# The last tile of a product network, worked off as two units of 64 batches

## The chip, the cores and the metric

One core of one Trainium2 chip runs the kernel. The metric is the device time in microseconds, median of several runs; lower is better. The kernel before takes 552.67 us (three runs, 552.6 to 552.82).

## The reference

A batch of 2048 rows has 26 features each. Every feature looks up one embedding of 64 floats in its own table. The reference then computes

```
emb   = tables[arange(26), inputs]              # 2048 x 26 x 64
lz    = emb.reshape(B, 26*64) @ lin_w + lin_b   # 2048 x 256
delta = einsum('bfe,of->boe', emb, inner_w)     # 2048 x 256 x 64
lp    = sqrt(sum(delta * delta, axis=-1))       # 2048 x 256
h     = relu(concat([lz, lp]) @ w1 + b1)        # 2048 x 32
out   = sigmoid(h @ w2 + b2)                    # 2048 x 1
```

All of it is float32. The squared length of delta is a quadratic form of the 26 x 26 Gram matrix of a row's embeddings, and that is how the kernel computes it: it never makes delta.

## The kernel before

The batch is cut into 16 tiles of 128 rows. Each tile goes through the same stages, and buffers that a tile uses (`emb`, `xt`, `diag`, `pairs`) exist twice, chosen by the tile's number modulo 2.

**Gather (POOL, L191 to L203).** 26 indirect DMAs per tile, each of which fetches 128 embeddings of 64 floats. A partition of `emb` is one of 64 batches of one half of the features; the second dimension of the row index, `h`, picks the first or the second 64 batches of the tile. The 13 chunks `c` are signalled in four blocks of 4, 4, 4 and 1 chunks. From the third tile on POOL first waits until the tile two before has been turned.

**Turn (PE, L248 to L256).** One transpose per chunk makes `turned`: 128 partitions are the 64 embedding elements of the first 64 batches and those of the second 64. There are two `turned` banks; ACT copies blocks 0 and 2 to `xt` (L337 to L341), DVE blocks 1 and 3. A block waits for the copy of the block two before it.

**Gram products (PE, L264 to L277).** Eight steps per tile, each of four float32 matmuls that fill one of three `gram` banks. A matmul takes four batches at once: 64 rows of the array, 128 weight columns, 104 moving columns. Odd steps use the lower 64 partitions of `xt`, even steps the upper ones, because `h = step % 2`. Only the 26 x 26 blocks on the diagonal are wanted: ACT empties the banks of even steps and DVE those of odd steps, four copies per step (`keep_diagonal`, L309). A step waits for the emptying of the bank three steps before.

**Linear part (PE, L278 to L282).** 52 matmuls of 64 rows, 32 weight columns and 64 moving columns, again on the two row halves in turn, with `fold` (the product of `lin_w` and `w1`, made once).

**Relay (SP, L168 to L176).** When both engines have emptied the tile's last banks, four DMAs put the 26 partitions of `diag` onto the 104 partitions of `pairs`.

**Quadratic form and head (PE L284 to L302, DVE L416 to L427, ACT L347 to L351).** 14 matmuls of 104 rows, 128 weight columns and 128 moving columns into `sums`; DVE clamps them (`square`), ACT takes the square root (`lp`), PE adds four small matmuls to `head`, DVE makes `hid`, and PE makes one column of the result. After the last tile ACT takes the sigmoid and SP stores it.

PE works a tile off completely, its head included, before it turns the next one. Each float32 matmul shows in the profile as two records, each transpose as one.

**Prelude.** SP loads the first tile's indices, then `inner_w`, then 30 further index loads (L157 to L159), then `lin_sb` and five small tensors; DVE turns the indices of tiles 1 to 15 into row numbers (L379, L380) ahead of the copies that PE's first matmuls wait for (L383 to L390).

Of the kernel before, what the change touches and what calls it, by code (L numbers as in the profile page):

```python
# [5 lines left out]
def product_network_kernel(  # L6
# [11 lines left out]
):  # L18

# [17 lines left out]
    P = 128  # L37
# [16 lines left out]
    HALF_F = BANK // HID  # L54

# [6 lines left out]
    with ctx:  # L62
# [88 lines left out]

        @block.sync
        def _(sp):
            load_indices(sp, 0, slice(0, 1), idx_loaded[0])
            sp.wait_ge(pads_zero, 1)
            sp.dma_start(inner_sb[:, :, 0:F], inner_w.rearrange("(p h) f -> p h f", h=OH)).then_inc(inner_loaded, 16)
            for t in range(1, TILES):  # L157
                load_indices(sp, 0, slice(t, t + 1), idx_loaded[1])
                load_indices(sp, 1, slice(t, t + 1), idx_loaded[1])  # L159
            sp.dma_start(lin_sb[:, :, :], lin_dram).then_inc(lin_loaded, 16)  # L160
            sp.dma_start(w1_sb[:, :, :].rearrange("p (c h) n -> p c h n", h=OH),
                         w1.rearrange("(c p h) n -> p c h n", p=P, h=OH)).then_inc(small_loaded, 16)
            sp.dma_start(lin_b_sb[:, :], lin_b.rearrange("(p h) -> p h", h=OH)).then_inc(small_loaded, 16)
            sp.dma_start(b1_sb[:, :], b1.rearrange("(p o) -> p o", o=1)).then_inc(small_loaded, 16)
            sp.dma_start(w2_sb[0:HID, :], w2).then_inc(small_loaded, 16)
            sp.dma_start(w2_sb[HID:HID + 1, :], b2.rearrange("(p o) -> p o", o=1)).then_inc(small_loaded, 16)

            for t in range(TILES):  # L168
                s = t % BUF
                sp.wait_ge(diag_kept[0], (t + 1) * STEPS // 2)  # L170
                sp.wait_ge(diag_kept[1], (t + 1) * STEPS // 2)
                if t >= BUF:
                    sp.wait_ge(square_done, t - BUF + 1)
                for l in range(L):
                    sp.dma_start(pairs[s][l * F:(l + 1) * F, :, :],  # L175
                                 diag[s][0:F, l * Q:(l + 1) * Q, :]).then_inc(relaid[s], 16)  # L176
            sp.wait_ge(sig_ready, 1)
            sp.dma_start(out_dram, y_sig[:, :]).then_inc(out_stored, 16)
            sp.wait_ge(out_stored, 16)

        @block.gpsimd
        def _(pool):
# [8 lines left out]
            for t in range(TILES):  # L191
                s = t % BUF
                if t < 2:
                    pool.wait_ge(rows_ready, t + 1)
                if t >= BUF:
                    pool.wait_ge(tile_turned, (t - BUF + 1) * NB)
                for k, chunks in enumerate(BLOCKS):
                    for c in chunks:
                        for h in range(2):
                            nc.gpsimd.indirect_dma_start(  # L200
                                emb[s][:, c, h, :], None, table_rows,
                                bass.IndirectOffsetOnAxis(ap=idx_row[:, t, h, c:c + 1], axis=0)
                            ).then_inc(gathered[s][k], 16)  # L203

        @block.tensor
        def _(pe):
# [39 lines left out]
            for t in range(TILES):  # L246
                s, use = t % BUF, t // BUF
                for k, chunks in enumerate(BLOCKS):  # L248
                    n = t * NB + k
                    pe.wait_ge(gathered[s][k], (use + 1) * len(chunks) * 2 * 16)  # L250
                    if n >= 2:
                        pe.wait_ge(xt_kept[k % 2], t * NB // 2 + k // 2)
# [5 lines left out]
                pe.wait_ge(xt_kept[0], (t + 1) * NB // 2)  # L258
                pe.wait_ge(xt_kept[1], (t + 1) * NB // 2)
                if t == 0:  # L260
                    pe.wait_ge(pads_zero, 2)
                    pe.wait_ge(fold_kept[0], 1)
                    pe.wait_ge(fold_kept[1], 1)
                for step in range(STEPS):  # L264
                    n = t * STEPS + step
                    h = step % 2
                    rows = slice(h * E, (h + 1) * E)
                    if n >= GRAMS:
                        m = n - GRAMS
                        pe.wait_ge(diag_kept[m % 2], m // 2 + 1)  # L270
                    for g in range(GROUPS):
                        b0 = step // 2 * STEP_B + g * QUAD
# [5 lines left out]
                for f in range(F):  # L278
                    for h in range(2):
                        rows = slice(h * E, (h + 1) * E)  # L280
# [3 lines left out]
                pe.wait_ge(relaid[s], (use + 1) * L * 16)  # L284
                if t == 0:
                    pe.wait_ge(ww_ready, Q)
                    pe.wait_ge(bias_ready, 1)
# [5 lines left out]
                pe.wait_ge(lp_ready, t + 1)  # L293
                for h in range(2):
                    for oh in range(OH):
                        last = nc.tensor.matmul(head[h][0:HID, 0:HB], w1_sb[:, OH + oh, :],  # L296
                                                lp[:, oh, h * HB:(h + 1) * HB],
                                                start=False, stop=(oh == OH - 1))
                last.then_inc(hid_done, 1)
                pe.wait_ge(hid_ready, t + 1)  # L300
                nc.tensor.matmul(sums[:, y_col + t:y_col + t + 1], hid[:, :], w2_sb[:, :],  # L301
                                 start=True, stop=True).then_inc(y_done, 1)  # L302

        def keep_turned(copy, s, k):
            chunks = BLOCKS[k]
            dst = xt[s][:, :, 0:F].rearrange("p b (u c) -> p c u b", u=2)[:, chunks[0]:chunks[0] + len(chunks), :, :]
            return copy(dst, turned[k % 2][:, 0:len(chunks) * P].rearrange("p (c u b) -> p c u b", u=2, b=HB))  # L307

        def keep_diagonal(copy, s, n):  # L309
            step = n % STEPS  # L310
            first = step % 2 * HB + step // 2 * STEP_B
            for j in range(QUAD):
# [15 lines left out]
        def _(act):  # L328
            load_indices(act, 1, slice(0, 1), idx_loaded[0])
            act.wait_ge(outer_turned, 1)  # L330
# [6 lines left out]
            for t in range(TILES):  # L337
                s = t % BUF
                for k in range(0, NB, 2):
                    act.wait_ge(tile_turned, t * NB + k + 1)  # L340
                    keep_turned(nc.scalar.copy, s, k).then_inc(xt_kept[0], 1)  # L341
                if t >= BUF:
                    act.wait_ge(relaid[s], t // BUF * L * 16)
                for step in range(0, STEPS, 2):
                    act.wait_ge(gram_done, t * STEPS + step + 1)
                    keep_diagonal(nc.scalar.copy, s, t * STEPS + step).then_inc(diag_kept[0], 1)
                act.wait_ge(square_kept, t + 1)  # L347
                if t > 0:
                    act.wait_ge(hid_done, t)
                nc.scalar.activation(lp[:, :, :].rearrange("p h b -> p (h b)"),  # L350
                                     square[:, :, :].rearrange("p h b -> p (h b)"), ACT.Sqrt).then_inc(lp_ready, 1)  # L351
            act.wait_ge(y_done, TILES)
# [3 lines left out]
        def _(dve):  # L356
# [22 lines left out]
            dve.wait_ge(idx_loaded[1], 2 * 16 * (TILES - 1))  # L379
            rows_of(slice(1, TILES), 1)  # L380
# [9 lines left out]
            last.then_inc(inner_spread, 1)  # L390
            dve.wait_ge(outer_kept, 1)
# [14 lines left out]
            for t in range(TILES):  # L406
                s = t % BUF
                for k in range(1, NB, 2):
                    dve.wait_ge(tile_turned, t * NB + k + 1)
                    keep_turned(nc.vector.tensor_copy, s, k).then_inc(xt_kept[1], 1)  # L410
                if t >= BUF:
                    dve.wait_ge(relaid[s], t // BUF * L * 16)
                for step in range(1, STEPS, 2):
                    dve.wait_ge(gram_done, t * STEPS + step + 1)
                    keep_diagonal(nc.vector.tensor_copy, s, t * STEPS + step).then_inc(diag_kept[1], 1)
                dve.wait_ge(square_done, t + 1)  # L416
                if t > 0:
                    dve.wait_ge(lp_ready, t)
                nc.vector.tensor_scalar(square[:, :, :].rearrange("p h b -> p (h b)"), sums[:, 0:OH * P], 0.0, None,  # L419
                                        ALU.max).then_inc(square_kept, 1)  # L420
                dve.wait_ge(hid_done, t + 1)
                if t > 0:
                    dve.wait_ge(y_done, t)
                for h in range(2):
                    last = nc.vector.tensor_scalar(hid[0:HID, h * HB:(h + 1) * HB], head[h][0:HID, 0:HB],  # L425
                                                   hid_bias[:, :], 0.0, ALU.add, ALU.max)
                last.then_inc(hid_ready, 1)  # L427

# [25 lines left out]
```

## Time and profile before

| | |
|---|---|
| median of 3 runs | 552.67 us |
| the profiled execution | 552.48 us |
| its span, first to last instruction | 550.7 us |
| PE busy | 418.7 us (76%) |
| POOL busy | 393.9 us (72%) |
| DVE, ACT busy | 135.1 us, 134.2 us (25%, 24%) |

"Idle before" in a row is the time that the engine stood still ahead of these instructions, and after the arrow stands what ended it. "issue" means that the profile shows no other engine or DMA that was waited for.

### The profile page before, as it was taken

Reading aid. Unit: us, or ns where it says so; the run is one execution under the profiler, and the core shown is the slowest. Engines: PE = TensorE matmul, PEld = TensorE weight load, DVE = VectorE, ACT = ScalarE, POOL = GpSimd, SP = SyncE. Lnnn points to the kernel's source line nnn. Section 1 sums busy time; section 2 is a strip of 40 time slices with the busy share of each in tenths; the row PEclk is TensorE's granted clock in tenths of the full one; section 3 lists DMA queues with packets and bytes.
Section 4 is the critical chain, followed back from the end, with each engine's and each line's share of the span. In section 5 each row is a group of like instructions: output and inputs, shape, how many; then the busy total and the mean of one; then the engine's idle time right before and its main releaser. Section 6 shows DMA issues by size and latency. Waiting matters only on the chain.

```text
span 550.7 us, 8733 instructions
## 1 busy us (share of the span) xinstructions
PE 418.7 (76%) x3654; PEld 386.7 (70%) x3654; DVE 135.1 (25%) x373; ACT 134.2 (24%) x324; POOL 393.9 (72%) x424
## 2 busy tenths in 40 slices
PE   0089996889797888796786959868696875949587
PEld 0059895879696777795685849768595865849576
DVE  1240132313130414141211314021131411213131
ACT  0020142314130505141302213031231412113141
POOL 6777777777777777777777777777777777777700
PEclk9999999655857677968565665757656595676758
DMA  2532222222222222222232222213222121222201
GB/s 25 99 90 27 26 41 41 55 27 29 54 34 48 28 55 27 55 33 50 27 55 27 55 26 27 55 27 55 26 55 27 26 55 27 55 27 48 34 5 29
DMA packets 23065, 22.20 MB, mean 40 GB/s; under 512 B 13042, under 2 KB 14706, under 8 KB 23026
## 3 DMA queue, kind: packets, MB, share of 16 engines
q0 software_dynamic: 13312, 13.66, 19.0%
q1 hardware_dynamic: 9570, 7.98, 5.3%
q8 instruction: 29, 0.48, 0.4%
q14 instruction: 10, 0.08, 0.0%
q10 hardware_dynamic: 144, 0.01, 0.0%
HBM read 15.64 MB, written 0.01 MB: 28 GB/s over the span
## 4 chain that ended last, share of the span: by engine, by line
POOL 71%; issue 23%; PE 3%; DMA 1%; SPq 0%; DVE 0%; POOLq 0%; ACT 0%; DVEq 0%
POOL emb L200 71%; PE gram L273 2%; PE sums L290 1%; DMA emb<-in_L_rec_tables_dram,idx_row 0%; DMA idx_raw<-in_r_inputs_dram 0%; DMA pairs<-diag 0%; SPq L175 0%; POOLq L62 0%; DVE diag L313 0%; PE head L296 0%; PE turned L254 0%; DVE square L419 0%; ACT lp L350 0%; PE sums L301 0%; DVE hid L425 0%
## 5 line engine op out<-in xcount | busy, mean ns | idle before, releaser
L200 POOL DMA_INDIRECT emb<-in_L_rec_tables_dram,idx_row x416 | 392.9, 945 | 128.7 <-issue 126.5
L273 PE MATMUL gram<-xt 64*128 64x104 f32 x1024 | 156.4, 419 | 12.3 <-ACT xt L307 6.5
L273 PEld LDWEIGHTS gram<-xt 64*128 64x128 f32 x1024 | 151.7, 312 | 17.3 <-ACT xt L307 8.2
L313 DVE COPY diag<-gram 26x104 f32<-26x104 f32 x256 | 85.4, 334 | 99.5 <-PE gram L273 96.9
L313 ACT COPY diag<-gram 26x104 f32<-26x104 f32 x256 | 85.5, 334 | 90.6 <-PE gram L273 88.3
L281 PE MATMUL head<-xt,fold 64*32 64x64 f32 x1664 | 94.6, 284 | 0.0
L281 PEld LDWEIGHTS head<-xt,fold 64*32 64x32 f32 x1664 | 90.3, 136 | 2.9 <-issue 2.9
L290 PE MATMUL sums<-pairs,ww 104*128 104x128 f32 x448 | 70.9, 332 | 19.4 <-DMA pairs<-diag 19.4
L290 PEld LDWEIGHTS sums<-pairs,ww 104*128 104x128 f32 x448 | 67.8, 243 | 23.7 <-DMA pairs<-diag 23.7
L254 PE MATMUL turned<-ident,emb 128*128 128x128 f32 x208 | 47.6, 383 | 44.4 <-DMA emb<-in_L_rec_tables_dram,idx_row 40.6
L254 PEld LDWEIGHTS turned<-ident,emb 128*128 128x128 f32 x208 | 33.7, 192 | 54.3 <-DMA emb<-in_L_rec_tables_dram,idx_row 47.5
L307 ACT COPY xt<-turned 128x512 f32<-128x512 f32 x32 | 32.8, 1025 | 82.2 <-PE turned L254 82.2
L350 ACT ACTIVATE lp<-square 128x256 f32<-128x256 f32 x16 | 6.7, 416 | 184.0 <-DVE square L419 184.0
L419 DVE TENSOR_SCALAR square<-sums 128x256 f32<-128x256 f32 x16 | 6.8, 425 | 161.7 <-PE sums L290 161.7
L307 DVE COPY xt<-turned 128x512 f32<-128x512 f32 (+1 forms) x32 | 22.4, 699 | 81.9 <-PE turned L254 81.9
L241 PEld LDWEIGHTS head<-w_sb,linT 128*128 128x128 f32 x104 | 22.3, 333 | 0.0
L296 PE MATMUL head<-lp,w_sb 128*32 128x64 f32 x128 | 10.6, 228 | 15.4 <-ACT lp L350 15.4
L241 PE MATMUL head<-w_sb,linT 128*128 128x32 f32 x104 | 22.2, 400 | 0.0
L210 PE MATMUL gram<-ident,inner_rows 128*104 128x128 f32 x2 | 0.6, 424 | 27.4 <-DVE inner_cols L387 27.4
L296 PEld LDWEIGHTS head<-lp,w_sb 128*32 128x32 f32 x128 | 7.9, 113 | 18.6 <-ACT lp L350 18.6
L210 PEld LDWEIGHTS gram<-ident,inner_rows 128*104 128x104 f32 x2 | 0.3, 184 | 27.3 <-issue 27.3
L301 PE MATMUL sums<-w_sb,hid 33*128 33x1 f32 x32 | 7.1, 289 | 8.9 <-DVE hid L425 8.9
(35 smaller groups left out, 55.8 us busy)
## 6 DMA issues: line engine op xcount, KB each, us to landing
emb<-in_L_rec_tables_dram,idx_row POOLq DMA_INDIRECT x416, 2.7
pairs<-diag SPq DMA_DIRECT2D x64, 91.0 KB
lin_sb<-in_L_rec_lin_w_dram SPq DMA_DIRECT2D x1, 1664.0 KB
idx_raw<-in_r_inputs_dram SPq DMA_DIRECT2D x31, 6.5 KB, 2.2
w_sb<-in_L_rec_w_dram SPq DMA_DIRECT2D x1, 64.0 KB
inner_sb<-in_L_rec_inner_w_dram SPq DMA_DIRECT2D x1, 26.0 KB, 2.4
idx_raw<-in_r_inputs_dram ACTq DMA_DIRECT2D x1, 6.5 KB, 2.5
lin_b_sb<-in_L_rec_lin_b_dram SPq DMA_DIRECT2D x1, 1.0 KB
```

Of the source, the lines that this page charges most:

```text
L200: nc.gpsimd.indirect_dma_start(emb[s][:, c, h, :], None, table_rows, bass.IndirectOffsetOnAxis(ap=idx_row[:, t, h, c:c + 1], axis=0)).then ...
L241: last = nc.tensor.matmul(head[bk][:, col * HID:(col + 1) * HID], linT[:, f, oh, :, :].rearrange("p r e -> p (r e)"), w1_sb[:, oh, :], sta ...
L254: last = nc.tensor.transpose(turned[k % 2][:, i * P:(i + 1) * P], emb[s][:, c, :, :].rearrange("p h e -> p (h e)"), ident[:, :])
L273: last = nc.tensor.matmul(gram[n % GRAMS][:, g * K:(g + 1) * K], xt[s][rows, b0:b0 + QUAD, :].rearrange("p b f -> p (b f)"), xt[s][rows, b ...
L281: nc.tensor.matmul(head[h][0:HID, 0:HB], fold[rows, f, :], xt[s][rows, :, f], start=(f == 0), stop=False)
L290: last = nc.tensor.matmul(sums[:, oh * P:(oh + 1) * P], ww[:, q, oh, :], pairs[s][:, q, :], start=(q == 0), stop=(q == Q - 1))
L296: last = nc.tensor.matmul(head[h][0:HID, 0:HB], w1_sb[:, OH + oh, :], lp[:, oh, h * HB:(h + 1) * HB], start=False, stop=(oh == OH - 1))
L301: nc.tensor.matmul(sums[:, y_col + t:y_col + t + 1], hid[:, :], w2_sb[:, :], start=True, stop=True).then_inc(y_done, 1)
L307: return copy(dst, turned[k % 2][:, 0:len(chunks) * P].rearrange("p (c u b) -> p c u b", u=2, b=HB))
L313: last = copy(diag[s][0:F, 0:F, first + j:first + STEP_B:QUAD].rearrange("p f g -> p g f"), gram[n % GRAMS][j * SLOTS:j * SLOTS + F, 0:GRO ...
L350: nc.scalar.activation(lp[:, :, :].rearrange("p h b -> p (h b)"), square[:, :, :].rearrange("p h b -> p (h b)"), ACT.Sqrt).then_inc(lp_rea ...
L419: nc.vector.tensor_scalar(square[:, :, :].rearrange("p h b -> p (h b)"), sums[:, 0:OH * P], 0.0, None, ALU.max).then_inc(square_kept, 1)
```

## The change

Work is now listed in 17 units. Units 0 to 14 are tiles 0 to 14 as before. Tile 15 becomes unit 15 (its first 64 batches) and unit 16 (its second 64 batches). A unit of one half gathers 13 indirect DMAs instead of 26, turns them onto 64 partitions instead of 128, has four gram steps, all on the lower 64 partitions, 26 linear matmuls, a relay and a quadratic form over 64 batches instead of 128, and its own head. PE turns block 0 of unit 16 between the products and the head of unit 15, and blocks 1 to 3 after that head. In unit 16 each gram bank is emptied by both engines, two copies each, and two of the four relay DMAs are issued by ACT.

In the prelude the 30 index loads become four, issued behind `lin_sb`; five small loads go to ACT's queue; DVE makes the row numbers of tiles 1 to 15 behind the copies for PE.

```diff
+    UNITS = [(t, (0, 1)) for t in range(TILES - 1)] + [(TILES - 1, (0,)), (TILES - 1, (1,))]
+    FINAL = len(UNITS) - 1
+    FIRST_STEP = [sum(STEPS // 2 * len(halves) for _, halves in UNITS[:u]) for u in range(len(UNITS) + 1)]
...
+        def relay(eng, u, l):
+            s, n = u % BUF, len(UNITS[u][1]) * HB
+            return eng.dma_start(pairs[s][l * F:(l + 1) * F, :, 0:n], diag[s][0:F, l * Q:(l + 1) * Q, 0:n])
...
-            for t in range(1, TILES):
-                load_indices(sp, 0, slice(t, t + 1), idx_loaded[1])
-                load_indices(sp, 1, slice(t, t + 1), idx_loaded[1])
             sp.dma_start(lin_sb[:, :, :], lin_dram).then_inc(lin_loaded, 16)
...
+            for fh in range(2):
+                for h in range(2):
+                    sp.dma_start(idx_raw[fh * HB:(fh + 1) * HB, 1:, h, :],
+                                 idx_dram[:, 1:, h, fh * FH:(fh + 1) * FH]).then_inc(idx_loaded[1], 16)
+
+            for u in range(FINAL):
+                sp.wait_ge(diag_kept[0], FIRST_STEP[u + 1] // 2)
+                sp.wait_ge(diag_kept[1], FIRST_STEP[u + 1] // 2)
+                if u >= BUF:
+                    sp.wait_ge(square_done, u - BUF + 1)
                 for l in range(L):
...
+                    relay(sp, u, l).then_inc(relaid[u % BUF], 16)
+            sp.wait_ge(diag_kept[0], FINAL_KEPT)
+            sp.wait_ge(diag_kept[1], FINAL_KEPT)
+            sp.wait_ge(square_done, FINAL - BUF + 1)
+            for l in range(L // 2):
+                relay(sp, FINAL, l).then_inc(relaid[FINAL % BUF], 16)
...
+            for u, (t, halves) in enumerate(UNITS):
+                s = u % BUF
...
+                if u >= BUF:
+                    pool.wait_ge(tile_turned, (u - BUF + 1) * NB)
                 for k, chunks in enumerate(BLOCKS):
                     for c in chunks:
-                        for h in range(2):
+                        for i, h in enumerate(halves):
...
-                    for i, c in enumerate(chunks):
-                        last = nc.tensor.transpose(turned[k % 2][:, i * P:(i + 1) * P],
-                                                   emb[s][:, c, :, :].rearrange("p h e -> p (h e)"), ident[:, :])
+                    for i, c in enumerate(BLOCKS[k]):
+                        last = nc.tensor.transpose(turned[k % 2][0:nh * E, i * P:(i + 1) * P],
+                                                   emb[s][:, c, 0:nh, :].rearrange("p h e -> p (h e)"), ident[:, :])
...
+                for step in range(STEPS // 2 * nh):
+                    n = FIRST_STEP[u] + step
+                    h = step % nh
                     rows = slice(h * E, (h + 1) * E)
...
-                        last = nc.tensor.matmul(sums[:, oh * P:(oh + 1) * P], ww[:, q, oh, :], pairs[s][:, q, :],
+                        last = nc.tensor.matmul(sums[:, oh * P:oh * P + n], ww[:, q, oh, :], pairs[s][:, q, 0:n],
                                                 start=(q == 0), stop=(q == Q - 1))
...
+            for u in range(FINAL):
+                turn(u, range(NB))
+                products(u)
+                if u == FINAL - 1:
+                    turn(FINAL, range(1))
+                finish(u)
+            turn(FINAL, range(1, NB))
+            products(FINAL)
+            finish(FINAL)
...
+            for step in range(STEPS // 2):
+                act.wait_ge(gram_done, FIRST_STEP[FINAL] + step + 1)
+                keep_diagonal(nc.scalar.copy, FINAL, step, range(0, 2)).then_inc(diag_kept[0], 1)
+            act.wait_ge(diag_kept[0], FINAL_KEPT)
+            act.wait_ge(diag_kept[1], FINAL_KEPT)
+            act.wait_ge(square_done, FINAL - BUF + 1)
+            for l in range(L // 2, L):
+                relay(act, FINAL, l).then_inc(relaid[FINAL % BUF], 16)
+            root(FINAL)
...
-            dve.wait_ge(idx_loaded[1], 2 * 16 * (TILES - 1))
-            rows_of(slice(1, TILES), 1)
             dve.wait_ge(inner_loaded, 16)
...
             last.then_inc(inner_spread, 1)
+            dve.wait_ge(idx_loaded[1], 4 * 16)
+            rows_of(slice(1, TILES), 1)
```

DVE empties the other two blocks of each bank of unit 16, `range(2, QUAD)`, and `square`, `lp` and `hid` of a half unit are 64 batches wide.

## Rows read from the trace of the kernel before

**Rows 1.** The page's chain that ended last, shares of the span by engine.

```profile
POOL 71%; issue 23%; PE 3%; DMA 1%; SPq 0%; DVE 0%; POOLq 0%; ACT 0%; DVEq 0%
```

**Rows 2.** Waits (us, times, longest) of POOL; the page's DMA issues (count, landing us).

```profile
POOL emb L200 <- issue: 126.5, 415, 0.3
...
emb<-in_L_rec_tables_dram,idx_row POOLq DMA_INDIRECT x416, 2.7
```

**Rows 3.** Timeline (start us, us, engine ...) of tile 15 up to its products.

```profile
519.10 1.44 PE L254 MATMUL turned<-ident,emb 128*128 128x128 f32 x8
522.61 0.94 POOL L200 DMA_INDIRECT emb<-in_L_rec_tables_dram,idx_row  x1 [0.31 <-issue]
525.35 0.48 PE L254 MATMUL turned<-ident,emb 128*128 128x128 f32 x1 [1.42 <-DMA emb<-in_L_rec_tables_dram,idx_row]
526.34 10.05 PE L273 MATMUL gram<-xt 64*128 64x104 f32 x64 [0.51 <-issue]
528.43 1.39 ACT L313 COPY diag<-gram 26x104 f32<-26x104 f32 x4 [3.44 <-PE gram L273]
```

**Rows 4.** Timeline of tile 14: its last transpose, and its quadratic form.

```profile
493.00 0.48 PE L254 MATMUL turned<-ident,emb 128*128 128x128 f32 x1 [1.46 <-DMA emb<-in_L_rec_tables_dram,idx_row]
511.61 5.02 PE L290 MATMUL sums<-pairs,ww 104*128 104x128 f32 x28 [1.73 <-DMA pairs<-diag]
```

**Rows 5.** The chain in order of time, 537 to 551: start us, us, what.

```profile
537.47 0.35 DVE diag L313
540.24 2.35 DMA pairs<-diag
542.64 3.41 PE sums L290 x28
548.18 0.39 PE sums L301 x2
```

**Rows 6.** Timeline: turns that waited for no gather, and the products behind them.

```profile
147.29 1.68 PE L254 MATMUL turned<-ident,emb 128*128 128x128 f32 x8
151.53 0.75 PE L273 MATMUL gram<-xt 64*128 64x104 f32 x2 [0.89 <-ACT xt L307]
206.29 1.09 PE L254 MATMUL turned<-ident,emb 128*128 128x128 f32 x8
209.90 1.42 PE L273 MATMUL gram<-xt 64*128 64x104 f32 x14 [0.99 <-ACT xt L307]
```

**Rows 7.** Windows of L273: stretch, length, PE and PEld busy (records), clock, DMA.

```profile
526.45:527.20 0.75, 0.75 (x4) 0.75 (x5) 0.50 0.00 0
527.50:528.50 1.00, 1.00 (x11) 1.00 (x11) 0.50 0.00 0
```

**Rows 8.** Windows of L290, then of L281, then of L241.

```profile
110.00:116.50 6.50, 6.34 (x28) 6.05 (x28) 0.51 0.20 27
537.00:539.00 2.00, 2.00 (x42) 2.00 (x40) 0.50 0.00 0
41.00:50.00 9.00, 8.97 (x43) 9.00 (x44) 1.00 0.20 28
```

**Rows 9.** Windows of all engines: PE, PEld, DVE, ACT, POOL busy, clock, DMA, GB/s.

```profile
526.30:536.30 10.00, 9.96 (x64) 9.82 (x64) 3.98 (x12) 4.86 (x15) 0.00 (x0) 0.50 0.01 2
540.20:542.20 2.00, 2.00 (x38) 1.76 (x34) 0.00 (x0) 0.00 (x0) 0.00 (x0) 1.00 0.51 120
```

**Rows 10.** Timeline of the prelude: loads issued by SP, and DVE's and PE's first waits.

```profile
2.44 19.47 SPq L149 DMA_DIRECT2D idx_raw<-in_r_inputs_dram  x30
21.96 0.60 SPq L160 DMA_DIRECT2D lin_sb<-in_L_rec_lin_w_dram  x1
23.65 1.69 SPq L163 DMA_DIRECT2D lin_b_sb<-in_L_rec_lin_b_dram  x1
27.37 0.64 PE L210 MATMUL gram<-ident,inner_rows 128*104 128x128 f32 x2 [27.37 <-DVE inner_cols L387]
33.29 1.98 PE L234 MATMUL turned<-ident,lin_sb 128*128 128x128 f32 x8
```

More of the change, by code:

```diff
@@ L244, in _, with turn @@
             last.then_inc(fold_done, 1)
[L246 to L250, printed above, removed]
+            def turn(u, blocks):
+                s, nh = u % BUF, len(UNITS[u][1])
+                for k in blocks:
+                    n = u * NB + k
+                    pe.wait_ge(gathered[s][k], landed(u, k))
@@ L256, in _, with products @@
                     last.then_inc(tile_turned, 1)
[L258 to L266, printed above, removed]
+            def products(u):
+                s, nh = u % BUF, len(UNITS[u][1])
+                pe.wait_ge(xt_kept[0], (u + 1) * NB // 2)
+                pe.wait_ge(xt_kept[1], (u + 1) * NB // 2)
+                for step in range(STEPS // 2 * nh):
+                    n = FIRST_STEP[u] + step
+                    h = step % nh
@@ L301, in _ @@
[L301 to L312, printed above, removed]
+                pe.wait_ge(hid_ready, u + 1)
@@ new lines, in finish @@
+                nc.tensor.matmul(sums[halves[0] * HB:halves[0] * HB + n, y_col + t:y_col + t + 1], hid[:, 0:n],
+                                 w2_sb[:, :], start=True, stop=True).then_inc(y_done, 1)
+            pe.wait_ge(pads_zero, 2)
+            pe.wait_ge(fold_kept[0], 1)
+            pe.wait_ge(fold_kept[1], 1)
+            pe.wait_ge(ww_ready, Q)
+            pe.wait_ge(bias_ready, 1)
+            for u in range(FINAL):
[4 more added lines that the diff above has]
+                finish(u)
@@ new lines, in _, with keep_turned, keep_diagonal @@
+            turn(FINAL, range(1, NB))
+            products(FINAL)
+            finish(FINAL)
+        def keep_turned(copy, u, k):
+            s, nh, chunks = u % BUF, len(UNITS[u][1]), BLOCKS[k]
+            dst = xt[s][0:nh * E, :, 0:F].rearrange("p b (u c) -> p c u b", u=2)
+            return copy(dst[:, chunks[0]:chunks[0] + len(chunks), :, :],
+                        turned[k % 2][0:nh * E, 0:len(chunks) * P].rearrange("p (c u b) -> p c u b", u=2, b=HB))
+        def keep_diagonal(copy, u, step, quads):
+            s, nh = u % BUF, len(UNITS[u][1])
+            n = FIRST_STEP[u] + step
+            first = step % nh * HB + step // nh * STEP_B
+            for j in quads:
@@ new lines, in _ @@
+            for u in range(FINAL):
+                for k in range(0, NB, 2):
+                    turned_block(u, k)
+                if u >= BUF:
+                    act.wait_ge(relaid[u % BUF], u // BUF * L * 16)
+                for step in range(0, FIRST_STEP[u + 1] - FIRST_STEP[u], 2):
+                    act.wait_ge(gram_done, FIRST_STEP[u] + step + 1)
+                    keep_diagonal(nc.scalar.copy, u, step, range(QUAD)).then_inc(diag_kept[0], 1)
+                if u == FINAL - 1:
+                    turned_block(FINAL, 0)
+                root(u)
@@ L353, in _ @@
+            root(FINAL)
+            act.wait_ge(y_done, FINAL + 1)
             nc.scalar.activation(y_sig[:, :], sums[:, y_col:y_col + TILES], ACT.Sigmoid).then_inc(sig_ready, 1)
@@ L405, in _, with keep_squares @@
             dve.wait_ge(bias_ready, 1)
[L406 to L419, printed above, removed]
-                                        ALU.max).then_inc(square_kept, 1)
[L421 to L425, printed above, removed]
+            def keep_squares(u):
+                n = len(UNITS[u][1]) * HB
+                dve.wait_ge(square_done, u + 1)
+                if u > 0:
+                    dve.wait_ge(lp_ready, u)
+                nc.vector.tensor_scalar(square[:, :, 0:n],
+                                        sums[:, 0:OH * P].rearrange("p (h b) -> p h b", h=OH)[:, :, 0:n], 0.0, None,
+                                        ALU.max).then_inc(square_kept, 1)
```

109 lines of the change are left out of this document (60 added, 49 removed).

## The prediction

> **What bounds the kernel now.** I read the chain that ended last first. POOL's indirect DMAs and the gaps between them are 94% of it [rows 1], and POOL never waited for another engine after its first DMA: 415 gaps of 0.30 us that end by "issue" [rows 2]. So the span is 416 gathers at 0.94 + 0.30, some 1.25 us, ahead of them 522.6 - 415 x 1.25 = 4 us, behind them a tail. The last gather is issued at 522.61 and its data is turned at 525.35 [rows 3]. From there to 550.7 is 25.3 us, and only this tail can be shortened.
>
> Then I read the timeline of the last tile for what PE does before that. PE turns the first blocks of tile 15 at 519.10 [rows 3], though the first blocks had landed before: with 1.25 us per gather, tile 15's first 13 gathers are issued by 522.61 - 12 x 1.25 = 507.6 and have landed 2.7 us later [rows 2], at 510. PE was busy with tile 14, whose last transpose could only start at 493.00, when its own gather landed [rows 4]. From there tile 14 needs 26 us until PE is free. This is what decides the case: a tile's latency on PE (26 us) is nearly as long as a tile's gather (26 x 1.25 = 32.5 us), so there are only 32.5 - 26 = 6.4 us of slack on PE between tile 14 and tile 15's last chunk. The change fills them with a second full latency.
>
> **The prelude.** Index loads move behind lin_sb on SP. Unit 1 needs its row numbers when POOL has issued unit 0, at 4.1 + 26 x 1.25 = 36.6 us. In the kernel before, lin_sb was issued at 21.96, and PE had it by 33.29 at the latest [rows 10], so it takes at most 11.4 us; issued at about 2.4 it has landed by 13.8. The 30 old index loads, the same 3840 pieces, took 19.47 us to issue and, taken like a gather, 2.7 more to land; even if the four new ones need all of that behind lin_sb, they are there by 36.0. In time by 0.6 us at worst, and by some 20 us if four issues cost like four. I take 0. If they were late, POOL's whole chain would shift by the excess, one for one. PE's first matmul, at 27.37 because DVE's copies stood behind the index wait [rows 10], moves forward by up to 20 us. That gives nothing: PE starts tile 14's last transpose when the gather lands either way [rows 4]. ACT's five loads (1.7 us for the dearest [rows 10]) end long before ACT's first copy. Value 0, bounds 0 and 0.
>
> **What the halves remove.** Gathers: 13 + 13 for 26, the same 416, at the same pace; POOL's wait for the turn of tile 14 (done at 493.5) stands ahead of unit 16's first gather at 507.6, so it costs nothing. Unit 14's work does not change, so PE is free for unit 15 at 519.1 as before (tile 14's quadratic form took 5.02 us [rows 4]; at the best clock 3.41, so 517.5 at the earliest).
>
> **Unit 15 on PE.** All its data is there. Twelve steps of the new chain follow.
>
> (a) Turn, four blocks, no gather waited for: 151.53 - 147.29 = 4.24 us mostly at the low clock, 209.90 - 206.29 = 3.61 us at the high one [rows 6]. A transpose of 64 instead of 128 partitions still streams 128 columns of the identity, so no gain. I take 4.2: 523.3.
>
> (b) Gram products. Half the steps, but not half the time. While only one step runs, its records come every 0.75 / 3.5, some 213 ns, at clock 0.50; as soon as a second step runs on the other 64 rows, there are 11 records in 1.00 us, 91 ns [rows 7]. The two row halves work at the same time. Both half units put all four steps on the lower rows. So 4 x 8 = 32 records x 0.2135 = 6.83 us, and 0.38 until the last can be emptied (first step: 528.43 - 526.34 = 2.09 = 8 x 0.2135 + 0.38 [rows 3]): 7.2 us, against 10.05 + 0.4 for 64 records. Bounds: 3.8 at the high clock, 7.2 at the low. The full tile's whole gram stage ran at 0.50 [rows 9]; with half of the array's rows in use I see nothing that would raise it. 7.2: 530.5.
>
> The Trainium skill, "TensorE: Matmul & The Clock Gate", section "Part 3: Packing small matmuls", says that a weight load overlaps a running matmul only when it targets other rows of the array. By that rule a lone half would pay load and matmul one after the other; with 213 ns for each, (b) and (h) would be 13.7 + 0.4 us each and the time some 582. The trace does not agree: in the lone step of [rows 7] loads and matmuls both fill all of the 0.75 us. I give it no chance of its own.
>
> (c) Last emptying: four copies, 1.38 + 0.05: 531.9. (d) Relay: from the end of DVE's last copy at 537.82 to the quadratic form at 542.64, 4.8 us [rows 5]: 536.7. It is four issues of 0.79 and a landing of 2.35. Bytes are halved but pieces shrink from 3584 B to 256 B; SP's issues cost 0.60 to 1.69 us in the prelude [rows 10], so bounds 4.0 and 8. I take the relay's own 4.8. Beside it lie 52 linear records and block 0 of unit 16. The records come every 48 to 55 ns on two halves [rows 8]; on one half between that and double, 2.9 to 5.7 us, from 530.1; with 1.1 for the block PE is through at 534.1 to 536.9. Hidden, just.
>
> (e) Quadratic form, 28 records. Moving columns are halved, weight columns stay 128. With 128 weight columns and only 32 moving ones, L241 ran 43 records in 9.00 us, 209 ns each, no faster than the gram records with 104 [rows 8]. So the weights set the pace and I take no gain: 3.41 at the high clock [rows 5], 6.34 at the low one [rows 8], 5.02 where the clock rises in it [rows 4]. Should the halved columns count after all, 1.7 at best. In the last tile 1.00 was reached in the linear stage, after 13.9 us of uninterrupted work [rows 9]; here the stretch is short and ends in a wait for the relay. I take 5.0: 541.7.
>
> The same skill page, section "LDWEIGHTS (loading the stationary operand)", has the load cost go by the weights' columns and not by the rows. By it the halved batches save nothing here, and the trace agrees (209 ns at 32 moving columns).
>
> (f) Clamp, root, head, hid, result: 542.64 + 3.41 = 546.05 to 548.18 + 0.39 = 548.57, 2.5 us [rows 5]; everything is half as wide and one hid instruction is gone, I take 1.9 (bounds 1.7, 2.6): 543.6.
>
> **Unit 16.** Its gathers landed at about 525.3, 18 us before PE comes. (g) Blocks 1 to 3: first transposes, copy, transposes of block 2, copy, as in (a) less one block: 3.0 (2.6 to 3.6): 546.6. (h) Products, as (b), 7.2 (3.8 to 7.2): 553.8. Emptying by both engines (0.7 per step) is hidden under PE in all steps but the last. (i) Last emptying by halves: 0.75 instead of 1.43: 554.5. (j) Relay on two queues: two issues fewer in line, 0.79 + 0.03 + 2.35 + 0.04 = 3.2: 557.7; the linear stage, 2.9 to 5.7 from 553.4, could last until 559.1, which is the upper bound. (k) Quadratic form 5.0 (1.7 to 6.3): 562.7. (l) From its end to the end of the span: 546.05 to 550.7, 4.65; less the 0.6 of (f): 4.0: 566.7.
>
> **The sum.** 519.1 + 4.2 + 7.2 + 1.4 + 4.8 + 5.0 + 1.9 + 3.0 + 7.2 + 0.75 + 3.2 + 5.0 + 4.0 = 566.7 us of span, against 550.7. With the 1.8 us around the span (552.48 - 550.7) it is 568.5. The profiled execution is 0.2 us from the median, so this stands beside 552.67: slower by 15.8 us, 2.9%. What the change saves is small: 0.7 in (i), 1.6 in (j), 0.6 in (f) and (l) each, 7.2 of waiting for the last gathers. What it adds is a second relay (4.8), a second quadratic form (5.0), a second head (1.9), a second turn (3.0), and some 4 us for gram stages on one half of the array.
>
> **Rivals.** *High clock.* The same chain with 1.00 granted in most of it. 3.6 + 3.8 + 1.4 + 4.8 + 3.4 + 1.9 + 2.6 + 3.8 + 0.75 + 3.2 + 3.4 + 4.0 = 36.7, so 555.8 of span and 557.6 in time; 1.6 less if tile 14 is done at 517.5, 3.4 less if (e) and (k) halve: 552.6 at the very least. For it: the last tile's own quadratic form ran at 1.00. Against: the whole gram stage of the full tile, with twice the rows at work, was granted 0.50 [rows 9]. Mixed forms lie between 558 and 568.
>
> *Dear pieces.* The relay's 256 B pieces cost SP and ACT 1.0 to 1.7 us an issue instead of 0.79, four times and twice in line: 1.3 to 5.5 us more, 570 to 574. For it: lin_b_sb, 8 bytes a partition, took 1.69 us to issue; against: lin_sb, the largest load, took 0.60 [rows 10].
>
> *The cover works.* Unit 15 is off PE before unit 16's last chunk lands, so only a half-size tail stands behind 525.35: 0.5 + 0.5 for the last block, 7.2 + 0.75 + 3.2 + 5.0 + 4.0 = 21.1, span 546.5, time 548.3, faster by 4.4. It decides where PE is free for unit 15 more than its 25 us (a to f) ahead of 525.4, at about 501. The row says 519.1, and tile 14 cannot be done by 501 as its last transpose starts at 493.00 [rows 4]. It could only come if tile 14's stages shrank by 18 us. *The change does nothing to the end* needs the same in part.
>
> **Chances and range.** The forecast with mixed clocks, 564 to 573: 0.70. High clock, 554 to 564: 0.17. Dear pieces, above 570: 0.09. The cover works: 0.03. No difference: 0.01. A time to within 0.2%, about 1.1 us, can't be told from no change here. Slower 0.96, same 0.01, faster 0.03. The range 559 to 573 leaves out the fastest clocks and the dearest pieces.
>
> **What would show it.** In the profile after: 416 gathers in one unbroken chain to about 523.5; PE's turn of unit 15 at 517.5 to 519.5; gram records of a half unit about 213 ns apart (107 if the clock is high); two quadratic forms of 28 records, neither under 3 us; POOL's share of the last chain much smaller, as the chain now runs from tile 14's gathers over PE. I am wrong if unit 15's quadratic form ends before 530, if the gram stages take under 5 us, or if POOL shows a gap near 36 us.

## The result, and the profile after

The changed kernel takes 573.82 us (median of four runs, 573.2 to 575.8) against 552.63 us for the kernel before in the same session. The ratio is 1.0389, 95% interval 1.0364 to 1.0414: 21 us slower. On another chip the same kernel took 572.44 us (six runs, 568.65 to 573.74), ratio 1.0351 (1.0328 to 1.0375). The forecast was 568.5 us with a range of 559 to 573, so the sign was right and the size too small; the first median lies 0.8 us outside the range, the second 0.6 us inside it. The kernel before repeats within 0.8 us; the changed one spreads over 5 us and more, which is itself a finding; where the spread arises is read below.

The page of the changed kernel, first the chain that ended last by engine, then POOL's waits:

```profile
POOL 64%; issue 21%; PE 11%; DMA 2%; DVE 1%; ACT 1%; SPq 0%; DVEq 0%
...
POOL emb L213 <- issue: 126.5, 415, 0.3
```

POOL still gathers without a break (its row is that of [rows 2], to the tenth), but the chain leaves it earlier: PE's share has grown from 3% [rows 1] to 11%, POOL and its gaps fell from 94% to 85%. Here is PE's timeline from tile 14's quadratic form on. It comes from the second session's execution (span 571.4 us), because there unit 15 starts at 519.10, the very time of [rows 3], so that every later difference belongs to the new chain. Even gram steps use partitions 0 to 63 of `xt`, odd ones 64 to 127, and a half unit has all its steps on 0 to 63. Columns: start us, us, engine, line, operation, shapes, count, idle before and what ended it.

```profile
511.62 5.02 PE L304 MATMUL sums<-pairs,ww 104*128 104x128 f32 x28 [1.86 <-DMA pairs<-diag]
...
519.10 1.54 PE L267 MATMUL turned<-ident,emb 128*64 128x128 f32 x8
...
523.12 7.15 PE L287 MATMUL gram<-xt 64*128 64x104 f32 x32 [0.88 <-ACT xt L336]
530.20 5.91 PE L295 MATMUL head<-xt,fold 64*32 64x64 f32 x52
536.04 1.06 PE L267 MATMUL turned<-ident,emb 128*64 128x128 f32 x4
536.89 6.07 PE L304 MATMUL sums<-pairs,ww 104*128 104x64 f32 x28
...
544.99 1.92 PE L267 MATMUL turned<-ident,emb 128*64 128x128 f32 x8
...
548.14 7.12 PE L287 MATMUL gram<-xt 64*128 64x104 f32 x32 [0.50 <-DVE xt L336]
555.19 5.91 PE L295 MATMUL head<-xt,fold 64*32 64x64 f32 x52
561.03 6.24 PE L304 MATMUL sums<-pairs,ww 104*128 104x64 f32 x28
```

Read it by stage. Half a tile's gram stage takes 7.1 us, where the whole tile's took 10.05 [rows 3]. Half a tile's linear stage, 52 records, takes 5.91 us, which is exactly what the whole tile's 104 records took in the kernel before:

```profile
536.31 5.91 PE L281 MATMUL head<-xt,fold 64*32 64x64 f32 x104
```

Half a tile's quadratic form takes 6.1 to 6.2 us; the whole last tile's took 3.41 [rows 5]. Neither quadratic form has "idle before": PE came from the linear stage straight into it, so the relay had landed. Two windows of PE (stretch, length, busy time and records, clock, DMA share, GB/s) say why these are the slow forms; the first is tile 14's quadratic form, the second all that follows:

```profile
511.60:516.70 5.10, 5.02 (x28) 0.67 0.23 27
519.10:571.40 52.30, 46.01 (x263) 0.50 0.06 11
```

From unit 15's first transpose to the end, 52 us of which PE is busy for 46, the granted clock is 0.50; only the first half microsecond still had 0.95. In the kernel before it had risen to 1.00 in the last tile's linear stage [rows 9]. POOL no longer matters here: in neither trace of the changed kernel does PE wait for a gather in units 15 and 16.

### The profile page after: what moved, and what is told of

The parts are those of the page before. It is cut to its first block, busy times and chain, and to the rows that moved or that the text cites. A ratio compares the mean times of both kernels' runs of the same rounds, so it can differ in the third digit from the quotient of the medians.

```text
span 574.0 us, 8817 instructions
## 1 busy us (share of the span) xinstructions
PE 442.7 (77%) x3697; PEld 408.3 (71%) x3697; DVE 136.3 (24%) x376; ACT 136.1 (24%) x327; POOL 394.0 (69%) x424
## 4 chain that ended last, share of the span: by engine, by line
POOL 64%; issue 21%; PE 11%; DMA 2%; DVE 1%; ACT 1%; SPq 0%; DVEq 0%
POOL emb L213 64%; PE gram L287 4%; PE sums L304 3%; PE head L295 2%; PE turned L267 1%; DMA pairs<-diag 1%; DMA emb<-in_L_rec_tables_dram,idx_row 0%; DMA idx_raw<-in_r_inputs_dram 0%; PE head L310 0%; SPq L162 0%; ACT xt L336 0%; DVE xt L336 0%; PE sums L315 0%; ACT lp L379 0%; DVE square L466 0%
## 5 line engine op out<-in xcount | busy, mean ns | idle before, releaser
L287 PEld LDWEIGHTS gram<-xt 64*128 64x128 f32 x1024 | 158.7, 320 | 14.8 <-issue 8.4
L267 PE MATMUL turned<-ident,emb 128*128 128x128 f32 (+1 forms) x221 | 53.7, 397 | 59.2 <-DMA emb<-in_L_rec_tables_dram,idx_row 55.9
L304 PE MATMUL sums<-pairs,ww 104*128 104x128 f32 (+1 forms) x476 | 78.6, 341 | 19.3 <-DMA pairs<-diag 19.3
L304 PEld LDWEIGHTS sums<-pairs,ww 104*128 104x128 f32 x476 | 75.3, 252 | 23.5 <-DMA pairs<-diag 23.3
L267 PEld LDWEIGHTS turned<-ident,emb 128*128 128x128 f32 (+1 forms) x221 | 36.3, 191 | 71.9 <-DMA emb<-in_L_rec_tables_dram,idx_row 66.4
L336 ACT COPY xt<-turned 128x512 f32<-128x512 f32 (+1 forms) x34 | 34.8, 1024 | 105.7 <-PE turned L267 105.7
L379 ACT ACTIVATE lp<-square 128x256 f32<-128x256 f32 (+1 forms) x17 | 6.9, 404 | 190.6 <-DVE square L466 190.6
L336 DVE COPY xt<-turned 128x512 f32<-128x512 f32 (+3 forms) x34 | 23.6, 694 | 101.2 <-PE turned L267 101.2
L315 PE MATMUL sums<-w_sb,hid 33*128 33x1 f32 (+1 forms) x34 | 7.2, 279 | 9.1 <-DVE hid L475 9.1
L475 DVE TENSOR_SCALAR hid<-head,hid_bias 32x64 f32<-32x64 f32 x32 | 7.5, 267 | 21.0 <-PE head L310 21.0
```

The costliest lines, as they stand in the source:

```text
L267: last = nc.tensor.transpose(turned[k % 2][0:nh * E, i * P:(i + 1) * P], emb[s][:, c, 0:nh, :].rearrange("p h e -> p (h e)"), ident[:, :])
L287: last = nc.tensor.matmul(gram[n % GRAMS][:, g * K:(g + 1) * K], xt[s][rows, b0:b0 + QUAD, :].rearrange("p b f -> p (b f)"), xt[s][rows, b ...
L304: last = nc.tensor.matmul(sums[:, oh * P:oh * P + n], ww[:, q, oh, :], pairs[s][:, q, 0:n], start=(q == 0), stop=(q == Q - 1))
L315: nc.tensor.matmul(sums[halves[0] * HB:halves[0] * HB + n, y_col + t:y_col + t + 1], hid[:, 0:n], w2_sb[:, :], start=True, stop=True).then ...
L336: return copy(dst[:, chunks[0]:chunks[0] + len(chunks), :, :], turned[k % 2][0:nh * E, 0:len(chunks) * P].rearrange("p (c u b) -> p c u b" ...
L379: nc.scalar.activation(lp[:, :, 0:n], square[:, :, 0:n], ACT.Sqrt).then_inc(lp_ready, 1)
```

## Experiments

All ratios are to runs of the kernel before in the same session (medians 552.4 to 552.6 us).

**1. The prelude alone, in the kernel before.** SP's index loads, ACT's small loads and DVE's order are as in the change, the last tile as before.

> The kernel before with the changed prelude alone (index loads in four DMAs behind lin_sb, small loads on ACT's queue, row numbers after the copies). My theory: all of the loss comes from the last tile, so 552.6 within 0.2%. Rival: the earlier prelude shifts PE's stages and with them the clock at the end, or costs some us, then 554 to 557.

552.63 us against 552.49, ratio 1.0002 (0.9992 to 1.0012). The prelude costs and gives nothing. In the changed kernel's trace the row numbers of unit 1 are made at 13.4 to 14.8 us, 22 us ahead of their use at 36.6.

**2. The last tile's change alone, with the old prelude.**

> The changed kernel with the prelude of before. My theory: the same 573 to 575 as the whole change, 4% slower. Rival (the prelude has a share): 1 us or more below 573.8.

572.3 us (570.26 to 574.93), ratio 1.0354 (1.0312 to 1.0395). Within its spread this is the time of the whole change, so all of the loss is in the last tile.

**3. Unit 16 gathers 4 of its 13 chunks.** Run twice, the second time beside the changed kernel on the same chip.

```diff
-                    for c in chunks:
+                    for c in (chunks[:1] if u == FINAL else chunks):
```

The number of landings that PE waits for is lowered to match.

> The changed kernel in which unit 16 gathers only 4 of its 13 chunks (the others keep old data), so POOL ends 9 x 1.25 = 11.2 us earlier. My theory: PE's chain from tile 14 on sets the end, so the time stays at 573 to 575. Rival: the last gathers still bound part of the end, then up to 11 us less, 563.

> Unit 16 gathers 4 of 13 chunks (the others keep old data). The first time this was 570.5 against 573.8 on another chip. My theory: POOL's last 11.2 us are beside the path, the medians of the two kernels agree within their spread of 2 us. Rival: the last gathers cost the path 3 us, then it stands 3 us below the kernel beside it.

> The changed kernel itself, for a comparison on one chip with the next run. Its four times so far lie between 573.2 and 575.8, those of its near variants between 568 and 575. My theory: the spread comes from the clock granted to tile 14's quadratic form and to unit 15, which differs from execution to execution: 570 to 574 median.

The first time 570.53 us (568.12 to 574.46), the second 573.7 (568.48 to 574.49) beside 572.44 (568.65 to 573.74) for the changed kernel. With both on one chip, taking 11 us off the end of POOL's work gives nothing that can be told from the spread. The last gather of this kernel (second run) and, in the first trace, the last of the changed one:

```profile
511.07 0.94 POOL L213 DMA_INDIRECT emb<-in_L_rec_tables_dram,idx_row  x1 [0.30 <-issue]
```

```profile
522.71 0.94 POOL L213 DMA_INDIRECT emb<-in_L_rec_tables_dram,idx_row  x1 [0.30 <-issue]
```

So the change moved the bound of the end from POOL to PE. The traces also show where the spread comes from. In the second run's profiled execution (span 566.7 us) PE's rows begin like this:

```profile
511.36 3.39 PE L304 MATMUL sums<-pairs,ww 104*128 104x128 f32 x28 [1.83 <-DMA pairs<-diag]
...
517.22 1.06 PE L267 MATMUL turned<-ident,emb 128*64 128x128 f32 x8
...
520.74 4.74 PE L287 MATMUL gram<-xt 64*128 64x104 f32 x32 [0.98 <-ACT xt L336]
```

Tile 14's quadratic form took 3.39 us here, 5.02 in the trace above and 6.34 in the first profiled execution of the changed kernel, and unit 15's gram stage 4.74 instead of 7.15. Unit 15 began at 517.22, 519.10 and 521.26. In the kernel before, such differences largely vanish, because PE then waits for the last gathers anyway (1.42 us of idle time in [rows 3]); in the changed one they go through to the end. What sets the clock of tile 14's quadratic form was not tested. One thing more can be read in this execution: its clock was 1.00 when unit 15 began, fell within that gram stage, and both quadratic forms took 6.08 and 6.24 us all the same. The low clock at the end is not left over from a slow start.

**4. Half of the linear stage left out in units 15 and 16** (13 of 26 features).

```diff
-                for f in range(F):
+                for f in range(F if nh == 2 else F // 2):
```

> The changed kernel in which the linear stage of units 15 and 16 takes 13 of 26 features (the rest is left out). My theory: on one row half that stage's 52 records take 5.9 us and end after the relay, so it and not the relay holds the quadratic form; with 2.95 us the relay takes over: unit 15 loses at most 0.6 us (6.8 to 6.2 from its gram stage to its quadratic form), unit 16 about 1.5 (5.8 to 4.3), together some 2 us, 572. Rival: the relay with its 256 B pieces was the wait behind both, then no change, 574.

569.99 us (566.13 to 572.66). The spread hides most of 2 us, so the stages decide. The quadratic form of unit 15, then unit 16 in this kernel:

```profile
532.49 6.24 PE L304 MATMUL sums<-pairs,ww 104*128 104x64 f32 x28 [2.46 <-DMA pairs<-diag]
...
550.96 3.05 PE L295 MATMUL head<-xt,fold 64*32 64x64 f32 x26
555.29 6.24 PE L304 MATMUL sums<-pairs,ww 104*128 104x64 f32 x28 [1.28 <-DMA pairs<-diag]
```

The stage halved (26 records in 3.05 us), and only now PE waits for the relay: from the start of the linear stage to the quadratic form 4.33 us, where the changed kernel has 561.03 - 555.19 = 5.84. In unit 16 of the changed kernel the linear stage and not the relay was late, by 1.5 us. In unit 15 the race was close: 6.49 us from the start of the linear stage with the relay ending last, 536.89 - 530.20 = 6.69 in the changed kernel. It also settles the relay's price: with its 256 B pieces it needs what the prediction took for it (4.33 us is 0.38 + 0.75 + 3.2).

**5. Each linear matmul gets a twin on the other 64 rows** (old data, unused columns of the other bank).

```diff
                         nc.tensor.matmul(head[h][0:HID, 0:HB], fold[rows, f, :], xt[s][rows, :, f],
                                          start=(f == 0), stop=False)
+                        if nh == 1:
+                            nc.tensor.matmul(head[1 - h][0:HID, 2 * HB:3 * HB], fold[E:P, f, :], xt[s][E:P, :, f],
+                                             start=(f == 0), stop=(f == F - 1))
```

> The changed kernel in which each linear matmul of units 15 and 16 has a twin on the other 64 rows (old data, into unused columns of the other head bank), 104 records instead of 52. My theory: the two row halves work at the same time, so the stage stays at 5.9 us though it holds twice the records, as in a full tile; and with twice the activity the clock has a reason to rise as it did in the last tile of before, which would take up to 2.7 us off each quadratic form (6.2 to 3.5): 567 to 573. Rival: records cost the same wherever they run, then the stage takes 11 us and the time is 584.

567.6 us (567.28 to 568.6), ratio 1.0278 (1.0263 to 1.0294). With this added work the median is 5 to 6 us below the two medians of the changed kernel. Windows of this kernel over unit 15's linear stage and quadratic form, and over unit 16's gram stage, linear stage and quadratic form:

```profile
530.80:536.60 5.80, 5.80 (x105) 0.59 0.12 31
537.20:540.50 3.30, 3.30 (x29) 1.00 0.00 0
545.20:552.30 7.10, 7.10 (x34) 0.50 0.01 2
552.30:558.00 5.70, 5.70 (x105) 0.67 0.14 36
558.10:561.40 3.30, 3.30 (x30) 1.00 0.00 0
```

The trace of experiment 2 serves as a control, because its tile 14 and its unit 15 went at the same clock up to the linear stage (6.34 us for tile 14's quadratic form in both, 6.36 and 6.38 us for unit 15's gram stage). Its rows:

```profile
530.62 5.91 PE L300 MATMUL head<-xt,fold 64*32 64x64 f32 x52
...
537.31 6.07 PE L309 MATMUL sums<-pairs,ww 104*128 104x64 f32 x28
```

Twice the records fit into the same time, and with them the clock rose within the linear stage both times, so that each quadratic form took 3.3 us instead of 6.1 to 6.2: 5.6 us together. From the start of unit 15's linear stage to the end of the span it is 34.7 us with twins and 41.3 in the control. Two things are shown: a half unit's linear stage pays for rows it does not use, and the low clock in the quadratic forms goes with these half-used linear stages. What about the twins raised the clock, the other 64 rows or the double number of records, is not parted by this run, as they come together. The whole tile's gram stage, with both row halves at work, was granted 0.50 for 10 us [rows 9].

That matmuls on different rows of the array run at the same time is also what the Trainium skill says ("TensorE: Matmul & The Clock Gate", section "Part 3: Packing small matmuls"). The trace agrees: the 5.8 us window holds 105 records on two halves, where 52 on one half took 5.91 us.

**6. All four relay DMAs of unit 16 on SP.**

```diff
-            for l in range(L // 2):
+            for l in range(L):
                 relay(sp, FINAL, l).then_inc(relaid[FINAL % BUF], 16)
...
-            for l in range(L // 2, L):
-                relay(act, FINAL, l).then_inc(relaid[FINAL % BUF], 16)
```

> The changed kernel with all four relay DMAs of unit 16 on SP; both engines still empty each bank. My theory: the relay was in the shadow of the 5.9 us linear stage, so its 1.6 us more end at 0.38 + 0.75 + 4.8 = 5.9 us after the gram stage instead of 4.3, about level with that stage: 0.0 to 0.3 us slower than the changed kernel. Rival: the second queue was worth its 1.6 us.

574.39 us (573.48 to 574.86), ratio 1.0394 (1.0378 to 1.041): the same as the changed kernel within its spread, though not beside it in one session. In its trace the quadratic form again follows the linear stage without idle time, so the second queue was worth nothing there.

**7. The last tile left whole, with the other parts of the change**, and then each part by itself.

> The last tile left whole, with the other two parts of the change: both engines empty each bank and SP and ACT issue two relay DMAs each (and the changed prelude). My theory: from the gram stage's end to the quadratic form it was 6.3 us before; emptying and relay now take 4.3, but the linear stage of 5.9 us stands beside them, so only 0.4 us is gained: 552.2. Rival: the full 2.3 us, 550.3, or a loss because two engines on one bank disturb each other.

550.71 us (550.59 to 551.02), ratio 0.9968 (0.9956 to 0.998): 0.3% faster than before, by 1.9 us where I expected 0.4. The timeline of its last tile:

```profile
526.15 8.87 PE L287 MATMUL gram<-xt 64*128 64x104 f32 x64 [0.51 <-issue]
528.24 0.68 ACT L342 COPY diag<-gram 26x104 f32<-26x104 f32 x2 [3.46 <-PE gram L287]
...
534.95 5.91 PE L295 MATMUL head<-xt,fold 64*32 64x64 f32 x104
...
535.85 1.54 SPq L162 DMA_DIRECT2D pairs<-diag  x2
...
540.79 3.39 PE L304 MATMUL sums<-pairs,ww 104*128 104x128 f32 x28
```

The gram stage takes 8.87 us instead of 10.05 [rows 3]. The emptying of a bank takes 0.7 us instead of 1.39, so PE should wait less for the bank of three steps before. The pace fits: PE started 8 to 12 records in each microsecond of the stage before, and a steady 10 to 12 here, both at clock 0.50. Nothing in the page of before named that wait: PE's records overlap, and its busy time was 9.96 of 10.00 us [rows 9]. Two runs part the effects.

> whole_tile with all four relay DMAs of the last tile on SP: of the change only the emptying by both engines is left in the last tile (and the prelude). My theory after whole_tile: its 1.9 us come from the gram stage, 8.9 us instead of 10.05, because a bank is free after 0.7 us instead of 1.4; the second queue lies in the shadow of the linear stage. Emptying and relay then take 0.75 + 4.8 = 5.5 us from the end of the gram stage plus 0.1, so the quadratic form still follows the linear stage: 550.7 to 550.9. Rival: the two queues made the gain, then 552.3.

550.97 us (550.6 to 551.36), ratio 0.9975 (0.9964 to 0.9985). The gain of the gram stage is all there:

```profile
526.32 8.87 PE L287 MATMUL gram<-xt 64*128 64x104 f32 x64 [0.51 <-issue]
```

> The kernel before with the changed prelude and, in the last tile, two relay DMAs each on SP and ACT; each bank is still emptied by one engine. My theory: the gram stage keeps its 10.05 us, and the relay only ends 1.6 us sooner behind a linear stage of 5.9 us: at most 0.4 us gained, 552.2. Rival: the queues carry the gain of whole_tile, 550.7.

552.05 us (551.8 to 552.5), ratio 0.9993 (0.9984 to 1.0002). The gram stage is the old one:

```profile
526.42 10.07 PE L268 MATMUL gram<-xt 64*128 64x104 f32 x64 [0.51 <-issue]
```

Emptying by two engines carries 1.4 us, the second queue some 0.3, which the interval does not part from nothing. The Trainium skill, "DMA: Bandwidth & Descriptors", section "Issuing engines are not separate DMA queues", says that a second issuing engine saves only issue time, and here even that lay beside the linear stage.

**8. The version that beats both.** As in 7, and the eight linear features of block 0 are worked off while PE waits for the last gathers.

```diff
-            turn(FINAL, range(NB))
+            turn(FINAL, range(2))
+            pe.wait_ge(xt_kept[0], FINAL * NB // 2 + 1)
+            linear(FINAL, [f for f in range(F) if f % FH < CH])
+            turn(FINAL, range(2, NB))
```

Behind the gram stage the last tile then has the other 18 features only.

> As whole_tile, and 8 of the last tile's 26 linear features (those of block 0) are worked off while PE waits for the last gathers; 18 remain behind the gram stage, 72 records x 55 ns = 4.0 us. My theory: now the relay of 4.3 us ends last, and the gain is 6.3 - 4.3 = 2.0 us: 550.6, 0.35% faster than before. Rival: the clock at the end falls by the shorter work ahead of the quadratic form, then up to 2.9 us are lost again.

550.08 us (549.8 to 551.87), ratio 0.9963 (0.9949 to 0.9976). Four of the five times lie between 549.8 and 550.11 us; the fifth is 1.8 us longer and has no trace.

```profile
520.45 1.96 PE L276 MATMUL head<-xt,fold 64*32 64x64 f32 x32 [0.42 <-ACT xt L344]
...
526.22 8.87 PE L295 MATMUL gram<-xt 64*128 64x104 f32 x64 [0.51 <-issue]
535.02 4.15 PE L276 MATMUL head<-xt,fold 64*32 64x64 f32 x72
539.99 3.39 PE L311 MATMUL sums<-pairs,ww 104*128 104x128 f32 x28 [0.82 <-DMA pairs<-diag]
```

The early part fits into the gap (the gram stage starts 0.07 us later than in 7), and 5.0 us after the start of the remaining linear stage the quadratic form begins, now held by the relay. That is 0.7 us more than the 4.3 expected, mostly because the last landing took 3.06 us in this trace and 2.35 in [rows 5]; why was not tested. In its profiled execution the quadratic form starts 0.80 us earlier than in that of 7. The time near the expected 550.6 owes something to luck: I had put all 2.0 us of gain on the relay, but 1.9 us had come with 7, most of it in the gram stage, and the early part added 0.6.

## Why the prediction missed

The second trace of the changed kernel has unit 15's turn at 519.10, as [rows 3] have it for tile 15, and so allows the sum to be checked term by term. The forecast's span was 566.7 us, the measured one 571.4.

- *What bounds the end* was right. PE is the bound from tile 14 on, POOL's last 11 us are beside the path (experiment 3), and the cover rival fell for the reason given.
- *The prelude at 0* was right (experiment 1), and the time to spare was near the larger of its two figures: 22 us of "some 20".
- *(a), (g), turns*: 4.2 and 3.0 forecast, 4.02 and 3.15 measured.
- *(b), (h), gram stages on one row half*: 7.2 forecast. From their first record to the linear stage's they took 7.08 and 7.05 us. Right, and at clock 0.50 as forecast.
- *(c) and (d), emptying and relay*: quadratic form of unit 15 forecast at 536.7, began at 536.89. Right to 0.2 us, though by a close race: the linear stage and the block of unit 16 ended with the relay.
- *(j), relay of unit 16*: **this step failed**. It was put at 3.2 us behind (i), with the linear stage's 2.9 to 5.7 us only in the upper bound. Measured was 5.84 from the start of the linear stage to the quadratic form; experiment 4 shows that the relay alone would have allowed 4.33. The path at this point was 1.5 us longer than the term, because the linear stage and not the relay ends last there. The relay's own price was right. The 55 ns between records of [rows 8] belonged to two halves at work; one half alone takes 5.91 / 52 = 114 ns.
- *(e) and (k), quadratic forms*: **the larger error**. That halving the batches saves nothing was right (28 records of 64 moving columns, 6.24 us; tile 1 had 6.34 for 128 [rows 8]; at clock 1.00 it is 3.34 in experiment 5 against 3.39). But the row it was drawn from does not carry it: the 209 ns of L241 were at clock 1.00 and the 213 ns of the gram records at 0.50, while at 1.00 the last tile's quadratic form, also with 128 weight columns, took 3.41 / 28 = 122 ns a record. What paced L241 was not tested. So the reasoning was unsound and its result, no gain, right by luck. The prediction also set those 209 ns beside a rule of the Trainium skill ("TensorE: Matmul & The Clock Gate", section "LDWEIGHTS (loading the stationary operand)"), that a weight load's time goes by its columns. Those 209 ns do not test it. The clock was where **this step failed**: 5.0 us assumed a clock that rises on the way, measured were 6.07 and 6.24 at 0.50. Together 2.3 us. The prediction had written that the stretch is short and ends in a wait, and took the middle all the same. There was no wait ahead of either form, and the clock stayed low; in experiment 5, with 104 records on both halves in the linear stage instead of 52 on one, it rose both times.
- *(f), (l)*: 1.9 and 4.0 forecast, 2.03 and 4.1 measured.

Those two steps make 3.8 of the 4.7 us; small errors, nearly all of one sign, are the rest. The prediction's list of what the change saves and adds is no second proof of its 15.8 us: it comes to 18.7 - 10.7 = 8.0, as it leaves out unit 15's turn (4.2), its last emptying (1.4) and the 1.6 by which the last quadratic form was taken longer than 3.41, and counts 0.6 of the heads twice. The chain itself was added up right. In the first session the start came on top: unit 15 began at 521.26 in the profiled execution, where tile 14's quadratic form took 6.34 us. I had only allowed an earlier start than 519.1, because a better clock was in view and a worse one was not. That made the range too short at its upper end.

*Rivals.* High clock: fell for the time, though parts of it are seen in single executions (the gram stage of 4.74 us). Dear pieces: fell, by experiment 4; SP's two issues of unit 16's relay took 1.68 us there, 0.84 each, a little over the 0.79 assumed. The rule that the prediction took from the Trainium skill ("TensorE: Matmul & The Clock Gate", section "Part 3: Packing small matmuls"), a load overlapping a running matmul only on other rows, would have given 13.7 us for a lone half's gram stage and 582; the measurement decides against it, as 32 records on the same rows took 7.15 us.

## What to carry to other kernels

Before cutting the last piece of work in two to shorten its tail, ask each stage whether it halves. Here the gram stage kept 71% of its time, the linear stage 100%, and the quadratic form, whose time hardly changed with its moving columns, 100% at equal clock and more by the lower clock. Cover for a first half exists only if the engine that works it off is free early; compare the gap between that engine's arrival and the last transfer with a half's whole latency, not with half of a whole's. Where an engine seems 100% busy, do not believe it before you have halved the time in which its output banks are emptied: that was worth 1.4 us here, the one part of the change that paid.

## What the runs showed of the hardware

- TensorE was busy for 46.0 of 52.3 us and was granted 0.50 for nearly all of them, in stages that used 64 rows or were short. With twins on the other 64 rows in the linear stages alone, 1.00 was granted at the end of both (experiment 5): more matmuls, and 6.6 us less from there to the end.
- A stage's record rate on one half of the rows can be half of that on two: 114 ns against 57 ns for 32 weight and 64 moving columns. The clock did not show in the latter: 48 ns a record at 0.50 [rows 8], 53 ns at 1.00 [rows 9].
- With 128 weight columns, 28 records took 6.24 us for 64 moving columns and 6.34 for 128 at clock 0.50, and 3.34 and 3.39 us at 1.00.
- PE's busy time can hide a wait for a bank: 9.96 us busy of 10.00 became 8.87 us of stage once the banks came free sooner.
- One program can spread by 5 us when its path runs over PE, where the same work behind a POOL chain repeats within 0.8 us.
